# First cross attention of a Perceiver block: both later transposes of a head in a row, and its four probability-times-value quarters as one group

### Which function is being tuned?

```python
Q = q @ Wq.T + bq          # q: layernorm(x), 4 x 128 x 512
K = k @ Wk.T + bk          # k = v = ctx_1024, 4 x 2048 x 512
V = v @ Wv.T + bv
scores = jnp.einsum('bhqd,bhkd->bhqk', Q / math.sqrt(D_K), K)
attn_weight = _stable_softmax(scores)
attn = jnp.einsum('bhqk,bhkd->bhqd', attn_weight, V)
return attn.transpose(0, 2, 1, 3).reshape(b, -1, D_MODEL) @ Wo.T + bo
```

### What was edited?

In every slot that handles a previous head, the third and fourth quarter are turned one after the other, with no product between them. The four quarters of probabilities times values come as one group behind the slot's first V tile, and ahead of its second V tile if it has one. Only in the first slot of a later batch (`i % H == 0`) does the product of quarter 0 stay ahead of the V tile, since that tile overwrites V rows which this quarter reads. No instruction is added or taken away, and the other engines' lists stay as they are.

```diff
                 if before:
-                    values(s - 1, i - 1, n + (i - 1) // 4, 0)
                     turn_probs(s - 1, 2)
-                    values(s - 1, i - 1, n + (i - 1) // 4, 1)
                     turn_probs(s - 1, 3)
+                ahead = 1 if before and i % H == 0 else 0
+                for q in range(ahead):
+                    values(s - 1, i - 1, n + (i - 1) // 4, q)
                 if vt:
                     pe.wait_ge(k_read, s + (NZB + 1))
                     project_v(tile + 1, vt[0], pair)
                 if before:
-                    values(s - 1, i - 1, n + (i - 1) // 4, 2)
+                    for q in range(ahead, 4):
+                        values(s - 1, i - 1, n + (i - 1) // 4, q)
                 if len(vt) > 1:
                     wait_v(v0 + 1)
                     project_v(tile + 2, vt[1], pair)
-                if before:
-                    values(s - 1, i - 1, n + (i - 1) // 4, 3)
```

### What did one profiled run look like?

The page is one execution under the profiler, slowest core; times in us unless marked ns, Lnnn a source line. Parts: engine busy times, 40 slices in busy tenths (PEclk is TensorE's granted clock), DMA queues, the critical chain, the costliest instruction groups (busy, mean ns, idle before and its releaser), DMA issues.

```text
span 1607.1 us, 25800 instructions
## 1 busy us (share of the span) xinstructions
PE 1494.5 (93%) x10184; PEld 1048.2 (65%) x10184; DVE 616.0 (38%) x1050; ACT 514.5 (32%) x1047; POOL 216.2 (13%) x368
## 2 busy tenths in 40 slices
PE   7999999999999999998898889999999979797797
PEld 5867577767777677764447656777767735444576
DVE  5234644455444544444577531000000033627422
ACT  4234533454344533445233301111111103424111
POOL 4211520024111511000003001000000001203100
PEclk9999999999999999999997989999999989999799
DMA  5151300131011300115000433888888620120075
GB/s 224 32 199 28 131 19 22 27 97 55 21 27 50 109 21 21 28 27 224 40 1 1 198 143 140 328 305 319 311 306 323 248 105 0 60 98 1 12 269 197
DMA packets 46792, 191.60 MB, mean 119 GB/s; under 512 B 8040, under 2 KB 8168, under 8 KB 31344
## 3 DMA queue, kind: packets, MB, share of 16 engines
q1 hardware_dynamic: 45424, 186.13, 32.2%
q0 software_dynamic: 1280, 4.20, 0.8%
HBM read 158.31 MB, written 15.20 MB: 108 GB/s over the span
## 4 chain that ended last, share of the span: by engine, by line
PE 83%; DVE 7%; ACT 3%; issue 2%; POOL 2%; SPq 2%; DMA 2%; DVEq 0%; ACTq 0%; POOLq 0%
PE ps L1823 10%; PE ps L1833 9%; PE ps L1532 8%; PE ps L1605 8%; PE ps L1559 8%; PE ps L1561 7%; PE ps L1560 7%; PE ps L1524 7%; PE ps L1596 6%; PE ps L1616 4%; POOL arena L707 2%; PE ps L1960 2%; PE ps L1516 1%; ACT probs L765 1%; PE ps L1970 1%
## 5 line engine op out<-in xcount | busy, mean ns | idle before, releaser
L1081 DVE TENSOR_REDUCE negmax<-ps 128x1 f32<-128x1024 f32 x128 | 151.3, 1220 | 65.4 <-PE ps L1596 65.0
L1823 PEld LDWEIGHTS ps<-arena,w1q 128*128 128x128 f32 x1408 | 162.3, 192 | 16.1 <-issue 16.1
L1823 PE MATMUL ps<-arena,w1q 128*128 128x128 f32 x1408 | 162.6, 275 | 0.0
L1833 PE MATMUL ps<-arena 128*128 128x512 f32 x352 | 158.3, 592 | 0.0
L1559 PE MATMUL ps<-w_hi,ctx_hi 128*128 128x256 f32 x512 | 149.5, 292 | 8.8 <-DVE V L1073 8.0
L1605 PEld LDWEIGHTS ps<-ident,probs 128*128 128x128 f32 x1024 | 109.0, 141 | 74.4 <-issue 73.9
L1605 PE MATMUL ps<-ident,probs 128*128 128x128 f32 x1024 | 154.7, 284 | 0.1
L1089 DVE COPY probsT<-ps 128x512 f32<-128x512 f32 x128 | 87.9, 687 | 171.1 <-PE ps L1605 170.7
L765 ACT ACTIVATE probs<-ps,negmax 128x1024 f32<-128x1024 f32 x128 | 141.6, 1113 | 18.5 <-PE ps L1605 18.5
L1561 PE MATMUL ps<-w_hi,ctx_lo 128*128 128x256 f32 x512 | 144.8, 283 | 0.0
L1560 PE MATMUL ps<-w_lo,ctx_hi 128*128 128x256 f32 x512 | 144.8, 283 | 0.0
(11 more groups left out here) (240 smaller groups left out, 2173.7 us busy)
## 6 DMA issues: line engine op xcount, KB each, us to landing
w1q<-in_w SPq DMA_DIRECT2D x44, 1026.0 KB, 5.6
arena<-in_w SPq DMA_DIRECT2D x44, 1024.0 KB, 7.6
ctx_raw<-in_ctxT SPq DMA_DIRECT2D x16, 1024.0 KB, 4.9
K_rows<-K_tile SPq DMA_DIRECT2D x256, 64.0 KB, 2.0
tokens_at<-zeros SPq DMA_DIRECT2D x24, 256.0 KB, 3.4
arena<-in_wg SPq DMA_DIRECT2D x11, 512.0 KB, 4.5
arena<-in_wu SPq DMA_DIRECT2D x11, 512.0 KB, 5.2
arena<-in_wd SPq DMA_DIRECT2D x11, 512.0 KB, 6.9
```

Of the source, the lines that this page charges most:

```text
L1081: ins = dve.tensor_reduce(negmax[:, i % 2, 1 + c:2 + c], ps[:, 2 * c:2 * c + 2], AX.XY, ALU.max)
L1823: ins = pe.matmul(ps[:, q % 2, m * P:(m + 1) * P], w1q[q][:, k * FQ + m * P:k * FQ + (m + 1) * P], xg[:, k], start=(k == 0), stop=(k == KD ...
L1833: ins = pe.matmul(ps[:, 2], hT[q % 2][:, m], w2q[q][:, m], start=(q == 0 and m == 0), stop=(q == 3 and m == 3))
```

### How fast was the old version?

| | before |
|---|---|
| time, median of 3 runs | 1619.81 us (1618.28 to 1622.54) |
| profiled execution, its own time | 1609.02 us |
| its span | 1607.1 us |
| TensorE matmuls busy | 1494.5 us (93%) |
| VectorE busy | 616.0 us (38%) |
| ScalarE busy | 514.5 us (32%) |
| TensorE in the stretch 250 to 650 us | 96 to 99 of every 100 us busy, granted clock 1.00 |
| share of TensorE in the chain that ended last | 83% |

### Faster or slower?

The kernel now needs 1.5% less time.

| | before | after |
|---|---|---|
| time, median (lowest to highest) | 1619.05 us (1613.88 to 1622.54) | 1590.19 us (1587.13 to 1598.73) |
| ratio, with its 95% interval | | 0.9845 (0.9812 to 0.9878) |
| span of the profiled execution | 1607.1 us | 1588.0 us |
| matmuls busy, share of the span | 93% | 93% |
| weight loads busy, share of the span | 65% | 67% |

The changed kernel is faster by 28.9 us by the medians (1619.05 - 1590.19).

A forecast was written before the change was run, and what follows sets the result against it. TensorE was taken to bound the first cross attention, with every change of group costing time. Savings of 11.5 + 12 + 5 us less 3 us for a new wait gave about 26 us, hence 1594 us, between 1583 and 1607.

The forecast's parts named there:

- Slots with one V tile: First cross attention, 32 slots: closer-packed groups on TensorE save 0.36 us per slot, 11.5 us in all.
- Slots with two V tiles: First cross attention, 12 slots: 0.36 us saved each, plus 8 us of TensorE's waits for VectorE's V read, 12 us.
- Slots without V tiles: First cross attention: 6.4 us of waits for the fourth quarter's copy shrink, 5 us saved.
- the forecast limit over the exponentials: Slots without V tiles: the chain over the exponentials limits how far the 6.4 us of waits shrink; 5 us counted.
- A new wait of the V tile for the K tile's read: 44 slots: ScalarE's 0.69 us read, covered by only 0.93 us of turns, costs 0.05 to 0.1 us each, 3 us.
- The strongest way to the other side: 44 V tiles wait 1.4 us each for ScalarE's late K read: 62 us lost, about 1653 us; chance of slower 0.02.

### Why was the prediction right?

The main cause: TensorE bounds the first cross attention, and the change makes its groups of matmuls follow each other more closely and covers the wait for the read of the first V tile. A slot with one V tile fell from 10.41 to 10.01 us, one with two from 14.11 to 13.07 us, and the slots without V tiles, most of which were bound by a chain over ScalarE, gave 7 us more by their lengths in the traces, and 10.4 us by whole runs. Both parts of the change pay: with only the two turns joined and the products left in place, the kernel reached 0.9894 of its time before, against 0.9845 with the whole change. The kernel went from 1619.05 to 1590.19 us; forecast were 1594 us, between 1583 and 1607.

- *Slots with one V tile, forecast 0.36 us each and 11.5 us in all.* The forecast counted the two turns in a row (0.93 instead of 1.71 us to the V tile) less what two more quarters add to one group of products (0.42 us). The size per slot was right: 0.40 us by the trace. The total over 32 slots was too large. With the new order in these slots alone the kernel went from 1616.81 to 1610.79 us (ratio 0.9967, 0.9946 to 0.9988), 5.3 us (1.9 to 8.7 by the interval). The first of the 32 slots has no previous head and stays as it was. Slot 4 of a batch gains nothing: its scores need the last of four K tiles moved by DMA, and the shorter slot 3 ends before that has landed (before the change this was so in the first two batches only). In the changed kernel's trace, TensorE and its weight loads wait in the middle of such scores:

```profile
457.63 2.10 PE L1596 MATMUL ps<-K_rows,q_rows 32*128 32x512 f32 x8
458.60 0.29 PEld L1596 LDWEIGHTS ps<-K_rows,q_rows 32*128 32x128 f32 x2 [0.67 <-DMA K_rows<-K_tile]
```

  These scores last 2.10 us where undisturbed ones last 1.14 us. In the kernel with the new order in these slots alone, slot 8, which has no V tile, grew by 0.2 to 0.5 us behind the shortened slots. That leaves 8.2 us by the lengths of slots 0 to 8, inside the interval. Drops of the clock took another 8.6 us in its profiled execution; their share in its median is not shown.
- *Slots with two V tiles, forecast 12 us.* The forecast counted 8 us of waits for the read of the first V tile and 0.36 us of closer packing in each of 12 slots. Right: with the new order there alone the kernel went from 1616.81 to 1603.44 us (ratio 0.9931), 11.2 us. Both parts count: with the turns joined and the products left in place, the slot took 13.87 us and waited 0.43 us for the V read as before; with all four quarters behind the first V tile it took 13.07 us with no wait.
- *Slots without V tiles, forecast 5 us.* Too small. With the old order in them and the new one elsewhere the kernel took 1599.44 us, against 1589.05 us with the new order everywhere: 10.4 us, uncertain by some us, since the runs of either kernel spread over 6 to 8 us. The lengths of these slots in the traces make up about 7 us of it; where the rest comes from is not shown. Slots 9 fell from 9.42 to about 8.57 us and slots 9 to 11 of the last batch from about 9.5 to 8.6 us. Before, ScalarE stood idle for 0.34 us in such a slot 9 until the fourth turn was done and started the exponentials of the next head 8.16 us into the slot (526.16 - 518.00); now the turns are done earlier, and it starts them right behind its copy of the third quarter, at 7.30 us (514.09 - 506.79). Slots 10 and 11 of the other batches gained nothing, as the forecast limit over the exponentials had it; the list of ScalarE in such a slot of the changed kernel shows why (start us, us):

```profile
521.71 0.69 ACT L753 ACTIVATE K_tile<-ps,cols 128x512 f32<-128x512 f32 x1 [2.91 <-PE ps L1561]
522.30 1.05 ACT L779 ACTIVATE ctx_hi<-ctx_raw 128x1024 fp32r<-128x1024 f32 x1
523.24 0.59 ACT L772 ACTIVATE probsT<-ps 128x512 f32<-128x512 f32 x1
523.72 1.12 ACT L765 ACTIVATE probs<-ps,negmax 128x1024 f32<-128x1024 f32 x1
```

  From the K tile on, ScalarE runs without a gap: it rounds a piece of the next context (1.05 us) before it copies the third quarter and starts the exponentials. However early the turns are done, the exponentials start at the same time (8.36 us into slot 10 before, 8.37 us after), and these slots stay at 9.6 us.
- *A new wait of the V tile for the K tile's read, forecast 3 us of loss.* It is there, but smaller: 0.07 to 0.11 us in every second slot with a V tile of the first three batches, 1.3 us in all.
- *The strongest way to the other side, a late read of the K tile by ScalarE with 1.4 us of wait at each of 44 V tiles,* did not come about; ScalarE was idle when the K tile came (for 2.91 us in the row above), as its long idle time had said.

So the sum came out within 3 us of the measured gain, and so close partly by luck: by the partial kernels the one-V slots were forecast about 6 us too high and the slots without V tiles 5 us too low, and these errors cancel. By the lengths of slots in the traces both are smaller, 2 to 3 us each.

### What carries over to other kernels?

On an engine that is busy without a gap, the order of the work still costs: read from the timeline, start to start, what a group takes alone and what it adds to a longer group, and count the changes of group per turn of the loop. Put the work that needs nothing new where it covers the copy that the next group waits for, and check what else that takes time from: here a DMA of K rows that had been in time in two batches of four became late in all. Judge each kind of turn by the chain that bounds it, since the same change was worth 1.04, 0.85, 0.40 and 0 us in different slots of one loop.

### What did the runs show of the hardware?

A quarter of the products (four matmuls of 128 x 32 by 128 x 128, in eight records) takes 0.36 us from start to start between other groups, and adds only 0.21 us to a group of its own kind. Four 128 x 128 transposes took 0.58 us alone to the next product, and eight in a row 0.94 us. The traces show one thing that goes with it. Before the change the weight loads stand idle ahead of each of these groups, for nothing that the profile records, and the group's first load starts together with its first matmul, at 462.69 us; after the change the loads of the joined turns run from the K tile straight on and start 0.24 us ahead of their first matmul, at 442.50 us (first two rows before, third after):

```profile
462.69 0.16 PEld L1616 LDWEIGHTS ps<-probsT,V 128*32 128x32 f32 x8 [0.35 <-issue]
463.04 0.42 PEld L1605 LDWEIGHTS ps<-ident,probs 128*128 128x128 f32 x4 [0.20 <-issue]
442.26 1.03 PEld L1605 LDWEIGHTS ps<-ident,probs 128*128 128x128 f32 x8
```

From 60 to 760 us such idle time fell from 73.9 to 54.2 us ahead of turns and from 31.4 to 3.6 us ahead of products. That it makes up the whole difference, and why the loads wait, was not tried.

TensorE's granted clock falls to its lower level in slots that are far from idle. In the third batch of the changed kernel, the slot ahead of the fall had matmuls in flight in 8.34 of its 9.63 us, and no recorded wait ahead of the fall is longer than 1 us (start us, us, wait in brackets):

```profile
523.88 0.64 PE L1616 MATMUL ps<-probsT,V 128*32 128x128 f32 x16 [0.84 <-ACT probsT L772]
524.98 3.17 PE L1596 MATMUL ps<-K_rows,q_rows 32*128 32x512 f32 x8 [0.45 <-ACT probs L765]
528.08 1.97 PE L1605 MATMUL ps<-ident,probs 128*128 128x128 f32 x8
```

The eight turns at 528.08 us last 1.97 us instead of 1.09 us. The Trainium skill, page "TensorE: Matmul & The Clock Gate", Part 1, lists two levels, 2.4 GHz for a busy and 1.2 GHz for an idle engine, and calls the lower one the default. The trace agrees on two speeds, by the 1.97 and 1.09 us of the same eight turns; but the slot ahead of this fall was not idle, and where the page and the measurement differ, the measurement decides. Over all profiles, slots with a granted clock of 0.64 to 0.89 are full and half speed mixed, and within the first cross attention they came at slot 4 of the first batch, with waits of up to 1.5 us for a DMA, in slots 10 to 12, and in slots of the last batch, but in no slot of a steady row of one-V slots. Apart from slot 4 of the first batch each fall cost 1.6 to 5.6 us, and the same kernel had it in some batches and not in others: six executions of the kernel with the turns joined took 1593.4 to 1596.5 us at a mean granted clock of 0.961 or 0.962, and 1606.9 and 1608.1 us at 0.954. A single execution therefore can't settle a difference of less than about 15 us here; the lengths of slots at full clock agree to about 0.1 us between kernels and could.
